# More products of ones in TensorE's waits, from the first norm to attention's third slot

### What does this kernel compute?

```python
x = x + layernorm(global_attn(layernorm(x)))   # 256 tokens, 16 heads of 8
x = x + layernorm(ffn_stack(layernorm(x)))     # 6 layers: local attention + GELU FFN

def global_attn(x):
    q, k, v = heads(x @ qkv_w.T)
    scores = alpha * tanh(q @ k.T / beta)
    soft_bits, hexc = tanh(x @ hex_w.T), tanh(x @ q6_w.T)
    scores += lam * (soft_bits @ soft_bits.T) / 2          # the same for all heads
    scores += gate * (hexc @ M[h] @ hexc.T) / 6            # M[h]: a mixture of 7 transforms
    return softmax(causal(scores)) @ v @ out_w.T
```

### What was edited?

Two fillers grow or are put in ahead of the slots: six more products behind the turn of the normalized input, and three behind the projection of the bits. In slots 0, 1 and 2 there are new fillers of 3, 2, 4, 3, 3 and 2 products. They write `addb` (before its first sum), the second bank of `ptb` (before the first probabilities are turned; the wait on `aux_free` says that its projection has been read) and `ob` (before the first weighted values). Every product is a 128x128 bf16 tile of ones by 128x512 ones. Nothing else is changed.

```diff
@@ -614,13 +614,14 @@
             pe.wait_ge(id_loaded, 16)
             pe.wait_ge(normed, 1)
             to_features(xin, xt_ready)
-            keep_busy(addb[:, 0, :], 2)
+            keep_busy(addb[:, 0, :], 8)
             pe.wait_ge(xs_ready, 1)
             project(0)
             turn_weights()
             project(1)
             mixture()
             project(BITS)
+            keep_busy(addb[:, 0, :], 3)
 
             def slot(s):
                 if 2 <= s < GC + 2:
@@ -630,23 +631,33 @@
                 if s < GC:
                     raw(s, 0)
                 if s == 0:
+                    keep_busy(addb[:, 0, :], 3)
                     project(3)
                 if s == 1:
                     project(5)
                 if 2 <= s < GC + 2:
                     transpose_probs(s - 2, 3)
+                if s == 2:
+                    pe.wait_ge(aux_free, KEYS1 + 1)
+                    keep_busy(ob[:], 3)
                 if 1 <= s <= GC:
                     addend(s - 1, 1)
                 if s == 1:
                     project(6)
+                    pe.wait_ge(aux_free, BITS + 1)
+                    keep_busy(ptb[:, 1, :], 4)
+                if s == 2:
+                    keep_busy(ob[:], 2)
                 if 3 <= s < GC + 3:
                     turn_o(s - 3)
                 if s < GC:
                     raw(s, 1)
                 if s == 0:
                     project(VAL)
+                    keep_busy(addb[:, 0, :], 2)
                 if s == 1:
                     project(7)
+                    keep_busy(ptb[:, 1, :], 3)
                 if s == 2:
                     project(9)
                 if 2 <= s < GC + 2:
```

### Where does the old version spend its time?

The page is one execution under the profiler, slowest core; times in us unless marked ns, Lnnn a source line. Parts: engine busy times, 40 slices in busy tenths (PEclk is TensorE's granted clock), DMA queues, the critical chain, the costliest instruction groups (busy, mean ns, idle before and its releaser), DMA issues.

```text
span 334.6 us, 10751 instructions; the slowest of 8 cores (328.7 to 334.6 us)
## 1 busy us (share of the span) xinstructions
PE 288.6 (86%) x4383; PEld 203.6 (61%) x4383; DVE 234.9 (70%) x552; ACT 208.5 (62%) x434; POOL 134.9 (40%) x182
## 2 busy tenths in 40 slices
PE   6778997787999999999889998999999999997862
PEld 2555653235576676667667676775767767675752
DVE  3766684593877869688686886969778697885223
ACT  5646774242577585866838668495775857767250
POOL 4800000075471656526374363643735355262000
PEclk9955579998999999999999999999999999999855
DMA  4897000001005054130631406222081201002000
GB/s 105 222 306 244 0 2 0 0 2 50 4 0 162 3 148 131 42 123 0 184 98 43 119 3 196 84 83 80 1 239 43 66 2 30 25 1 66 4 0 16
DMA packets 14671, 24.50 MB, mean 73 GB/s; under 512 B 2739, under 2 KB 6750, under 8 KB 14622
## 3 DMA queue, kind: packets, MB, share of 16 engines
q1 hardware_dynamic: 13968, 23.58, 24.3%
q10 hardware_dynamic: 654, 0.22, 0.3%
HBM read 18.08 MB, written 0.13 MB: 54 GB/s over the span
## 4 chain that ended last, share of the span: by engine, by line
PE 30%; issue 17%; ACT 16%; DVE 11%; POOL 7%; ACTq 0%; POOLq 0%; DVEq 0%
PE tb L1177 5%; PE rawb L1107 5%; DVE nrm L984 4%; ACT L872 3%; PE attn L1121 3%; PE attn L1166 3%; PE tb L1198 3%; PE tb L1206 3%; PE attn L1137 2%; POOL part L809 2%; DVE O L1015 2%; POOL part L810 2%; POOL part L816 2%; ACT V L886 2%; ACT sq L847 2%
## 5 line engine op out<-in xcount | busy, mean ns | idle before, releaser
L809 POOL TENSOR_TENSOR part<-cs 128x256 f32<-128x256 f32 x48 | 34.8, 725 | 129.8 <-DVE cs L979 129.8
L979 DVE TENSOR_TENSOR cs<-rawb,rots 128x1024 f32<-128x1024 f32 x48 | 58.6, 1221 | 7.7 <-ACT sq L847 7.4
L816 POOL TENSOR_TENSOR part<-part,nrm 128x512 f32<-128x512 f32 x48 | 49.5, 1042 | 32.9 <-DVE nrm L999 31.1
L1107 PE MATMUL rawb<-w,X 128*128 128x512 f32 x96 | 51.2, 617 | 1.8 <-PEq L109 1.1
L847 ACT ACTIVATE sq<-rawb 128x512 f32<-128x512 f32 x48 | 28.5, 593 | 15.9 <-PE rawb L1107 15.9
L810 POOL TENSOR_TENSOR part<-cs 128x256 f32<-128x256 f32 x48 | 34.9, 726 | 0.0
L984 DVE TENSOR_REDUCE nrm<-sq 128x16 f32<-128x1024 f32 x24 | 29.1, 1214 | 3.2 <-ACT sq L847 3.2
L1137 PEld LDWEIGHTS attn<-kT,qT 64*32 64x32 f32 x1536 | 23.2, 109 | 11.3 <-ACT kT L880 9.2
L1121 PE MATMUL attn<-idf,part 128*128 128x128 f32 x192 | 27.8, 277 | 2.0 <-POOL part L816 2.0
L1158 PEld LDWEIGHTS attn<-Vs,pT 64*32 64x32 f32 x768 | 23.8, 111 | 8.6 <-ACT pT L895 8.3
L900 ACT ACTIVATE OT<-attn 128x512 f32<-128x512 f32 x24 | 14.3, 595 | 23.0 <-PE attn L1166 23.0
(11 more groups left out here) (204 smaller groups left out, 594.0 us busy)
## 6 DMA issues: line engine op xcount, KB each, us to landing
w<-w_qkv_dram SPq DMA_DIRECT2D x36, 256.0 KB, 4.5
Vs<-V SPq DMA_DIRECT2D x12, 390.0 KB, 3.6
w<-w_dram SPq DMA_DIRECT2D x18, 192.0 KB, 4.6
wo<-w_o_dram SPq DMA_DIRECT2D x12, 256.0 KB, 5.2
Vs<-V SPq DMA_DIRECT2D x6, 130.0 KB, 4.2
g_wqk_in<-g_qk_dram SPq DMA_DIRECT2D x2, 256.0 KB, 4.9
qks<-qk_scale_dram SPq DMA_DIRECT2D x1, 384.0 KB, 4.6
rotb<-rot_dram SPq DMA_DIRECT2D x1, 256.0 KB, 3.1
```

The costliest lines, as they stand in the source:

```text
L809: nc.gpsimd.tensor_tensor(dst[:, :, 0, :], c[:, :, 0, :], t[:, :, 1, :], ALU.add)
L816: nc.gpsimd.tensor_tensor(p3, p3, nrm[:, 2, UH * u:UH * u + UH].unsqueeze(2).to_broadcast([P, UH, HD]), ALU.mult).then_inc(scaled, 1)
L979: nc.vector.tensor_tensor(dst, src, tab, ALU.mult).then_inc(turned, 1)
L1107: mm(rawb[:, u % 2, :], X[:, l % 2, at(s % 2)], w[:, l % 2, UW * UNITS[u]:UW * UNITS[u] + UW], start=True, stop=True).then_inc(raw_ready, 1)
```

### How long did it take before?

| | us |
|---|---|
| median of 3 runs | 338.56 (337.95 to 339.99) |
| the profiled execution | 336.4 |
| its span, slowest core (core 5) | 334.6 |
| spans of the eight cores | 328.7 to 334.6 |
| TensorE busy on core 5 | 288.6 (86%) |
| VectorE, ScalarE busy | 234.9 (70%), 208.5 (62%) |

### What did the forecast say?

TensorE's clock was taken to set the pace in the first stage: 8 us saved less 1 us of delay leaves 7 us, so 338.6 - 7 = 331.6 us, between 327.5 and 339 us.

### What happened to the run time?

Run time went down by 1.2%.

| | before | with the change |
|---|---|---|
| median, us | 338.25 (337.92 to 339.99) | 334.13 (333.66 to 334.58 in the runs compared) |
| ratio | | 0.9877, 95% interval 0.9829 to 0.9925 |
| profiled execution, us | 336.4 | 334.58 |
| its slowest core, us | 334.6 (core 5) | 332.8 (core 3) |

The change gains 4.1 us by the medians. A second comparison, on another chip, gave 331.59 against 338.0 us (ratio 0.9816, 0.9773 to 0.9860). One execution of the first set, at 353.47 us, had a lower mean clock (0.80 to 0.89) on six cores and is left out. The two profiled executions lie closer together than the medians: 1.8 us in time, 2.0 us in the mean span of the cores (331.7 and 329.7 us). What follows splits up these 2.0 us.

The account below looks back on a forecast made before the run.

Parts of the forecast that it names:

- TensorE's low clock, some 30 us of the first stage: First stage, core 5: clock at 0.50 from before 16 us to 44 to 48 us, some 30 us, setting the pace.
- 26 more products of ones in its waits: First stage: fill for TensorE's short waits, about 6 us of work, nearly all inside waits of 0.4 to 1.6 us.
- The price of the low clock: Sixth score product to stage's end, cores 0 and 1: 10 us of low clock cost 3.9 us, 30 us at most 11.6.
- the cut to 8 us: First stage: 8 us taken instead of 11.6 us, since waits on ScalarE and VectorE in 20 to 35 us are not shortened.
- The 1 us taken off for products longer than their waits: First stage: 1 us counted as delay on the path, in the small groups that are longer than their waits.
- That all eight cores would hold the clock: First stage: assumed unsaid; strongest opposite case, clock falls on some core anyway, 340 us; chance 0.14 slower by over 1%.
- the layers behind it should only start earlier: Layers after the first stage: no change in time expected, only an earlier start; their own dips may shift a few us.
- the gain of the first stage: First stage: 8 us from the low clock removed, less 1 us of delay, leaves 7 us.

### Why was the prediction right in its direction, and where its sum missed?

The forecast was 331.6 us, between 327.5 and 339 us, faster by over 1% with a chance of 0.70. Measured were 334.13 us (ratio 0.9877), and 331.59 us (0.9816) when the comparison was repeated on another chip.

**The cause of the gain is the clock that the added columns hold, and this was right.** The prediction said that TensorE's low clock, some 30 us of the first stage, sets the pace there, and that 26 more products of ones in its waits would hold the full clock. With the added products made 8 columns wide instead of 512, the same instructions in the same order, the kernel took 340.06 us, 1.0058 of the time before: the granted clock fell to 0.50 by 16 us on all cores and the layers started at 63.6 us (before 63.9). With the full width the clock stays at 1.00 to 30 us or beyond on seven of eight cores, and the layers start at 58.5 us. The Trainium skill, page "TensorE: Matmul & The Clock Gate", Part 1, says that the throttled clock is the default and that activity releases it; this pair of kernels agrees, since they differ in nothing but the activity of the same instructions.

**The price of the low clock was sized well, in part by judgement.** It was taken from two cores of the kernel before, one 3.9 us slower than the other for a low clock said to be 10 us longer, and cut to 8 us for the whole stage. By finer stretches their clocks come back at 39.6 and 51.2 us, 11.6 us apart, so that 30 us would cost 10 us and not 11.6; the cut to 8 us was not worked out from rows. In the repeated comparison, where no core fell early, six cores began the last products of the stage at 47.9 to 48.2 us and the other two at 49.2 and 50.9 us, against a mean of 55.5 us before: 7.3 to 7.6 us on the six, 7.0 us in the mean of all. The 1 us taken off for products longer than their waits was not measured alone. On core 0 waits of 0.22 to 0.84 us remain behind five of the eight added groups, so these fit; behind the other three, of 3, 3 and 2 products between 12 and 16 us, none remains, and they may delay what follows.

**That all eight cores would hold the clock was a tacit step, and in the first profile it missed on one.** Core 3 fell between 11 and 12 us and started its layers at 63.2 us, 4.7 us later than the mean, and it was the slowest core. Two rows show what was different there: ScalarE waited 1.66 us for the second half of the weights (0.65 us on core 0), and so TensorE's wait ahead of the projections was 1.51 us in spite of the six added products (0.50 us on core 0). Over the four profiled executions that have all 26 products wide, 32 cores in all, this is the only wait at that place above 1.03 us, and core 3 the only one whose clock fell before 28 us; before the change the eight cores waited 1.05 to 1.63 us there, and all fell by 16 us. That the clock fell for this wait fits all of them, but no run changed it alone. The kernels with half of the fill show what each part does: with only the products ahead of the slots the clock is at 0.50 by 17 us on every core and not back before 46 us (337.73 us, 0.9986); with only those in the slots it falls by 16 us and is back by 28 us (334.71 us, 0.9924).

**The step that failed is "the layers behind it should only start earlier".** In the profiled executions the layers started 5.4 us earlier, but took 271.2 us instead of 267.8 us in the mean of the cores; in the repeat they started 6.9 us earlier and took 270.4 us. The chief part is in the ninth of their twelve items (half of the tokens in one layer), 2.9 us in the mean: TensorE stops at the four products that turn the attention's output O, on all eight cores between the first and the second weight load, though the first has already passed the semaphore that all four need. On five cores the profile shows it as a stall of 2.3 to 3.1 us with no releaser. What TensorE waits for is its own next instructions. They come by DMA in packets of 16 KB (35 packets, 0.57 MB, and 36 in a kernel with 204 more of TensorE's instructions), the packet at this place lands behind 9 us in which weight loads keep the DMA engines 88 to 101% busy, and TensorE goes on 1.2 to 1.6 us behind its end on all 40 cores of the five executions that have this stop. All 32 other stalls without a releaser, of 0.5 us or more at TensorE's products in the layers of the eight profiled executions, end as far behind such a packet. The change lengthens the program by 52 instructions (4,383 products and as many weight loads before, 4,409 of each after), and so moves the places in the work at which a new packet is needed.

Two runs show that both the place and the loads are needed. With the same fill, and fillers at the second norm and the start cut in pieces so that the program stands 256 instructions later than before the change, the stall is gone, one of 1.14 us in the fifth item is back where the kernel before had one of 1.13 us, and the kernel took 330.43 us (0.9793; the interval, 0.9741 to 0.9844, overlaps that of the change). With TensorE's program left as the change has it, and only the last layer's weights loaded 9.5 us later, the stall is gone too: the ninth item took 20.2 to 20.6 us on all cores, and the kernel 330.11 us (327.74 to 330.97) against 331.59 us (331.18 to 332.1) of the change beside it. That the layers merely start earlier is not the reason: in the kernel with narrow products they start at 63.6 us, where they started at 63.9 us before, and the stall is there.

**That the repeat came out at the 331.6 us of the forecast is luck.** It has the gain of the first stage at about its forecast size, but also the loss of 2.6 us in the layers that the forecast had put at nothing. The mean span of the cores in the profiled executions fell by 4.3 us, from 331.7 to 327.4 us, and the medians by 6.4 us; the two were taken on different chips.

The Trainium skill, page "Runtime: NRT & Kernel Launch", section "Instruction fetch mechanics", says that instructions come in 16 KiB blocks of 256 over a DMA queue of their own, and that crossing a block's boundary is mostly hidden. The packets' size agrees (0.57 MB in 35), and so does the return of the old stall after a shift by 256. At most boundaries no stall is seen either; at the one that meets a burst of weight loads it was up to 3.1 us.

**Left open:** the interval between the last two items grew from 18.6 to 19.9 us. In the first profile it went with a fall of the clock between 302 and 311 us on most cores, in the second on four cores with another stall of 1.0 to 1.3 us. That stall, too, ends 1.3 to 1.5 us behind the end of an instruction packet. The interval was back at 18.2 to 18.5 us when the program stood 256 instructions later than before the change, and not when the loads came later (18.2 to 21.6 us). Why the clock falls there on some cores and not on others was not tried.

### What carries over to other kernels?

Fill waits of TensorE where its clock is low in spite of a nearly full engine, and read the price from cores of one run that differ only in when the clock returns; the fill has to cover every wait of the stretch, since half of it only moved the fall or shortened the low stretch. Check the rest of the kernel as well: in a program long enough to be fetched by DMA, added instructions move the boundaries of its blocks, and a boundary that fell behind a burst of loads cost microseconds here, far away from the edit. An idle stretch of TensorE that the profile puts down to "issue", while the DMA engines are full, and that ends shortly behind an instruction packet (1.2 to 1.6 us here), is the sign, above all in the middle of a group whose first instruction has passed; delaying a load that isn't wanted soon took the stall away here.

### What was not expected of the hardware?

- A stall of 2.2 to 3.1 us at TensorE's products, some 200 us behind the edit, set by 52 instructions of program length. It is present in all four kernels of this length that had the loads in their old place, whether the clock was held or not. It is absent after a shift by 256 in all, and down to 0.34 us or less when the loads of that item were issued 9.5 us later. Like 32 other such stalls, it ends 1.2 to 1.6 us behind the end of a 16 KB packet of TensorE's instructions.
- A low stretch ended by 28 us instead of at 38 to 51 us when only waits inside the slots were filled: here the fill did not only keep the clock from falling, it also brought it back sooner.
